# Two waits of TensorE moved from ahead of the scores into the projection of C

**Profile.** The page is one execution under the profiler, slowest core; times in us unless marked ns, Lnnn a source line. Parts: engine busy times, 40 slices in busy tenths (PEclk is TensorE's granted clock), DMA queues, the critical chain, the costliest instruction groups (busy, mean ns, idle before and its releaser), DMA issues.

```text
span 1764.4 us, 83285 instructions
## 1 busy us (share of the span) xinstructions
PE 1640.6 (93%) x36194; PEld 1341.1 (76%) x36194; DVE 1371.8 (78%) x2637; ACT 1328.4 (75%) x2398; POOL 1194.4 (68%) x1194
## 2 busy tenths in 40 slices
PE   3787999999999999999999999999999999999984
PEld 2676878778787887878787787878778787887772
DVE  4687778778787877878787887878788787877775
ACT  5876878777877877788787777878777877877761
POOL 2455576867767686776768677676867767687751
PEclk8899999999999999999999999999999999999995
DMA  7000203112031211303121120312113031211211
GB/s 168 21 23 19 81 24 87 27 41 76 22 88 29 78 35 28 89 20 89 30 82 31 33 85 19 89 30 79 34 28 87 21 89 29 62 41 28 77 53 41
DMA packets 174084, 92.98 MB, mean 53 GB/s; under 512 B 78617, under 2 KB 169498, under 8 KB 173722
## 3 DMA queue, kind: packets, MB, share of 16 engines
q1 hardware_dynamic: 172452, 87.28, 17.9%
q10 hardware_dynamic: 1270, 0.38, 0.1%
HBM read 51.43 MB, written 36.18 MB: 50 GB/s over the span
## 4 chain that ended last, share of the span: by engine, by line
PE 58%; DVE 12%; ACT 12%; POOL 11%; issue 6%; DMA 1%; SPq 0%; ACTq 0%; POOLq 0%; DVEq 0%
PE ps L1490 29%; PE ps L1545 6%; PE ps L1473 5%; PE ps L1522 4%; DVE TAP L567 4%; ACT TAP L1183 3%; PE ps L1533 3%; POOL BB L912 3%; PE ps L1560 3%; PE ps L1633 2%; POOL CC L912 2%; PE ps L1565 2%; ACT BB L1175 2%; PE ps L1613 2%; DVE BB L564 1%
## 5 line engine op out<-in xcount | busy, mean ns | idle before, releaser
L1490 PE MATMUL ps<-UT,WALL 128*128 128x260 f16 x6912 | 867.3, 275 | 34.5 <-DVE TAP L567 30.9
L1490 PEld LDWEIGHTS ps<-UT,WALL 128*128 128x128 f16 x6912 | 647.5, 98 | 159.4 <-DVE TAP L567 46.8
L912 POOL TENSOR_TENSOR BB<-BB,TAP 128x512 f32<-128x512 f32 x256 | 327.1, 1278 | 279.6 <-DVE TAP L567 274.0
L912 POOL TENSOR_TENSOR CC<-CC,TAP 128x512 f32<-128x512 f32 x256 | 326.6, 1276 | 123.8 <-DVE TAP L567 123.6
L567 DVE SCALAR_TENSOR_TENSOR TAP<-ps,PAR,TAP 128x512 f32<-128x512 f32 x544 | 403.7, 742 | 0.0
L1175 ACT ACTIVATE BB<-ps,PAR 128x512 f32<-128x512 f32 x256 | 199.2, 778 | 241.4 <-PE ps L1490 241.4
L1183 ACT ACTIVATE TAP<-ps,PAR 128x512 f32<-128x512 f32 x544 | 373.0, 686 | 0.0
L564 DVE SCALAR_TENSOR_TENSOR CC<-ps,PAR,CC 128x512 f32<-128x512 f32 x256 | 191.8, 749 | 162.1 <-ACT TAP L1183 161.6
L564 DVE SCALAR_TENSOR_TENSOR BB<-ps,PAR,BB 128x512 f32<-128x512 f32 x256 | 191.8, 749 | 94.8 <-ACT TAP L1183 88.4
L1175 ACT ACTIVATE CC<-ps,PAR 128x512 f32<-128x512 f32 x256 | 201.2, 786 | 46.3 <-PE ps L1490 44.9
L1545 PEld LDWEIGHTS ps<-CC,BB 64*64 64x64 f32 x8192 | 145.4, 134 | 70.7 <-issue 70.7
(11 more groups left out here) (174 smaller groups left out, 2128.1 us busy)
## 6 DMA issues: line engine op xcount, KB each, us to landing
yo_d<-YSB SPq DMA_DIRECT2D x256, 64.0 KB
LNU<-in_L_attn_u SPq DMA_DIRECT2D x16, 512.0 KB
yd_d<-YSB SPq DMA_DIRECT2D x256, 32.0 KB
EU<-ecs_d SPq DMA_DIRECT2D x32, 256.0 KB
YDO<-yo_d SPq DMA_DIRECT2D x128, 64.0 KB
EU<-in_L_attn_u SPq DMA_DIRECT2D x16, 512.0 KB, 4.2
out<-XRB SPq DMA_DIRECT2D x32, 256.0 KB, 2.2
YDO<-yd_d SPq DMA_DIRECT2D x30, 256.0 KB
```

Of the source, the lines that this page charges most:

```text
L912: g_.tensor_tensor(dst, dst, TAP[tile][:, :], ALU.add).then_inc(f_pool.sem, 1)
L1490: i = mm(dst, w[:, k, wp, :], utp[:, k, up, cols], start=n == 0, stop=n == KT * len(PARTS) - 1, skip_group_check=quadrant)
```

**Old kernel.**

| what | value |
|---|---|
| time, median of 3 | 1769.69 us (1768.78 to 1770.62) |
| the profiled execution's own time | 1766.25 us |
| its span | 1764.4 us |
| mean granted clock of TensorE | 0.98 |
| busy: TensorE matmul | 1640.6 us, 93% |
| busy: VectorE | 1371.8 us, 78% |
| busy: ScalarE | 1328.4 us, 75% |
| busy: GpSimd | 1194.4 us, 68% |
| 300 to 1700 us: projections waited for a VectorE tap | 15.8 us, 39 times |
| 300 to 1700 us: scores waited for GpSimd's C | 12.5 us, 29 times |

**Reference program.**

```python
xBCzA = u @ W_in.T                      # x, B, C, z, A
xBC = sum(conv_w[:, k] * xp[:, k:k + L, :] for k in range(4)) + conv_b
Y_diag = einsum('bclhn,bcshn,bhcls,bcshp->bclhp', Cc, Bc, Lmat, Xc)      # Cc.Bc are the scores
states = einsum('bclhn,bhcl,bclhp->bchpn', Bc, decay_states, Xc)
S = S * d_c + s_c                       # scan over the chunks, gives prevs
Y_off  = einsum('bclhn,bchpn,bhcl->bclhp', Cc, prevs, exp(A_cum))
x = x + (Y_diag + Y_off + D * x) * silu(z + z_bias) @ W_out.T
x = x + mxfp4(layernorm(x)) @ mxfp4(weight).T + bias
```

**Patch.** The three waits of the scores are split. The one for GpSimd's C stays with the scores. The two for their banks (`ysb` of an earlier pair, `m` of the pair before) become `scores_free`, which is called inside the projection of C (or of z or x) of the same slot, in its second half, after two of that half's six products. Where a slot has no such projection it is called in its place; where it has no scores it does nothing. No arithmetic and no order of matmuls changes.

```diff
-            def products(dst, w, utp, cols, quadrant=False):
+            def products(dst, w, utp, cols, quadrant=False, amid=None):
                 n = 0
                 for k in range(KT):
                     for wp, up in PARTS:
+                        if amid and n == 2:
+                            amid()
                         i = mm(dst, w[:, k, wp, :], utp[:, k, up, cols], start=n == 0, stop=n == KT * len(PARTS) - 1,
                                skip_group_check=quadrant)
                         n += 1
                 return i
 
-            def project(ps_tile, w, p):
+            def project(ps_tile, w, p, amid=None):
                 for half in range(2):
-                    i = products(ps_tile[:, half, 0:HALO + HT], w, UT[p], slice(half * HT, half * HT + HALO + HT))
+                    i = products(ps_tile[:, half, 0:HALO + HT], w, UT[p], slice(half * HT, half * HT + HALO + HT),
+                                 amid=amid if half else None)
                 return i
...
-            def scores(tv, e, g, out_g):
+            def scores_free(g, out_g):
+
                 pe.wait_ge(y_act.sem, y_act.after("ysb", out_g))
                 pe.wait_ge(m_dve.sem, m_dve.after("m", g - 1))
+
+            def scores(tv, e, g):
                 pe.wait_ge(f_pool.sem, f_pool.after("c", tv))
...
+                    def amid():
+                        if has_back:
+                            scores_free(gb, out_earlier(b, v))
...
-                        project(psC, WALL[:, front, 1], p).then_inc(f_pe.sem, 1)
+                        project(psC, WALL[:, front, 1], p, amid).then_inc(f_pe.sem, 1)
                     if has_back:
-                        scores(tb, eb, gb, out_earlier(b, v))
+                        scores(tb, eb, gb)
```

More of the change, by code:

```diff
@@ L1493, in products, with project_z @@
                 return i
-            def project(ps_tile, w, p):
+            def project(ps_tile, w, p, amid=None):
                 for half in range(2):
-                    i = products(ps_tile[:, half, 0:HALO + HT], w, UT[p], slice(half * HT, half * HT + HALO + HT))
+                    i = products(ps_tile[:, half, 0:HALO + HT], w, UT[p], slice(half * HT, half * HT + HALO + HT),
+                                 amid=amid if half else None)
                 return i
-            def project_z(ps_tile, w, p):
+            def project_z(ps_tile, w, p, amid=None):
                 for half in range(2):
-                    i = products(ps_tile[:, half, 0:HT], w, UT[p], slice(half * HT + HALO, half * HT + HALO + HT))
+                    i = products(ps_tile[:, half, 0:HT], w, UT[p], slice(half * HT + HALO, half * HT + HALO + HT),
+                                 amid=amid if half else None)
                 return i
@@ L1758, in body @@
                             pe.wait_ge(f_dve.sem, f_dve.after("c1", tv))
-                            project_z(psC, WALL[:, W_Z, 1], 1 - p).then_inc(a_pe.sem, 1)
+                            project_z(psC, WALL[:, W_Z, 1], 1 - p, amid).then_inc(a_pe.sem, 1)
+                        else:
+                            amid()
                     elif front == "X":
@@ L1762, in body @@
                             pe.wait_ge(f_dve.sem, f_dve.after("c1", tv - 1))
-                            project(psC, WALL[:, W_X, 1], 1 - p).then_inc(f_pe.sem, 1)
+                            project(psC, WALL[:, W_X, 1], 1 - p, amid).then_inc(f_pe.sem, 1)
+                        else:
+                            amid()
                     else:
@@ L1816, in _ @@
             tokens(pair_turn(last, NP - 1, True), 1, NG - 1)
-            scores(pair_turn(last, NP - 1, True), 1, NG - 1, NG - 3)
+            scores_free(NG - 1, NG - 3)
+            scores(pair_turn(last, NP - 1, True), 1, NG - 1)
             states(last, NP - 1, NG - 1)
```

**Estimate beforehand.** TensorE was taken to set the pace, busy 93% of the span. Of at most 23 us to gain ahead of the scores a tenth, 2 us, was taken: 1767.5 us, no change that counts, range 1753 to 1773 us.

**After the run.** Slower: a run takes 0.89% more time than it did.

The changed kernel took 1785.18 us (median of 4 runs, 1782.45 to 1789.61) against 1769.24 us: a ratio of 1.0089, with an interval of 1.0067 to 1.0110. It is slower, by 16 us. The forecast was no change.

A forecast was written before the change was run, and what follows sets the result against it.

The forecast's parts named there:

- the 0.09 us: Step from projection of C into scores: extra over transposes, 23 us in 256 pairs; doubted that waits cause it, 2 us taken.
- The two waits are met long before their new place: Eight products into the projection of C: both moved waits already met, with 0.85 us of slack, so no new stall.
- The slower case: Projections of C that themselves waited stall some 0.3 us mid-way; 13 slots add 4 us, 1774 us; slower by over 0.2%: chance 0.16.
- The term that the prediction put at nothing: Waits between full-size matmuls of the projection: met ones cost nothing; delay to later instructions was given no size.

**Why the prediction was wrong, and what the change costs.**

The main cause of the 16 us is a wait that is an instruction of its own on TensorE's queue, placed where its condition is not yet met: it holds the queue, and the next page of instructions (16 KB, 256 of them) is asked for too late. With nothing but the order of the two moved waits swapped, so that the late one is carried by a weight load and the other, long met, stands alone, the kernel took 1772.1 us instead of 1783.5, against 1769.6 before the change. So 11.4 of the 13.9 us measured there hang on which of the two waits stands alone. In the traces nearly all of it lies where a page begins: these steps took 9.2 us more than before the change, and with the order swapped 1.4 us less. With the order swapped the gaps at the ninth product were also shorter, 0.28 us instead of 0.36 us, which is worth some 2 us net. The rest, 2.5 us (interval 0.4 to 3.7 us), is the price of waiting in that place at all; with the wait for the masked product alone in the projection it was 4 us.

Point by point:

- **The waits ahead of the scores do not cause the 0.09 us by which the step into them is longer: right.** With two of the three gone, the projection of C and the scores are still 1.42 us apart, and the step from the last product into the scores has a median of 204 ns in both kernels, where products are 111 ns apart. It goes with the passage from full-size to small tiles: into the outputs, with a 128x16 tile, the step is 204 ns as well, and into full-size transposes behind two waits it is 111 ns. The Trainium skill, TensorEngine Tiling (Array Packing), Key Properties, says that changing the tiling mode drains TensorE; the traces agree for this passage, at about 0.09 us.
- **The two waits are met long before their new place, with 0.85 us to spare: the step that failed.** It was read from one slot and taken for all 256. The masked product's end, counted from the start of the projection of C, differs by pair, and the ninth product is due at 0.89 us. In the slots whose scores are of pairs 3, 11 and 12 of a block the masked product ends at 1.18, 1.02 and 1.18 us (medians, before the change and after). Between 180 us and the end 44 projections had a gap there, 42 of them in these slots, 0.36 us more than the usual step on average. With the waits put back ahead of the scores in just these three slots the kernel took 1768.8 us, ratio 1.0002: without them there is no loss. (Pair 4 ends at 1.07 us before the change; its 15 gaps in that kernel cost nothing net.) The other wait, for ScalarE's copy of the outputs (`ysb`), was met in every slot, 0.79 us or more before the projection began, and with it alone in the projection the time was 1770.4 us.
- **The slower case, in which only a projection that itself waited for its tap stalls, 13 slots of 0.3 us, 4 us: the right mechanism, with a wrong condition and count.** A tap is a part of the convolution that VectorE reads from the banks, and the projection that overwrites them waits for it. The masked product ends about 1.24 us after the end of the tap that releases the projection. So any projection that starts less than some 0.3 us after its tap stalls, waited or not: in one such slot the tap had ended 0.22 us before the projection began, and the masked product ended 1.02 us after. That gave 44 stalls, not 13, and 16.8 us of gaps. Some 11.5 us of them came back at once ahead of the scores, where TensorE had waited for GpSimd's C before (12.5 us in 29 times, now 2.4 us in 2). Net the term was 5.3 us in the trace of the change, and 2.5 to 4 us in the times of the kernels that wait there without the late pages: near the 4 us given for it, though by another count and with a part given back that was not foreseen.
- **The term that the prediction put at nothing, and the larger one, some 10 us: a late wait also delays the instructions behind it.** The queue runs ahead of the matmuls, while the prediction took a wait to be looked at when the next product is due. In the kernel with the order swapped the separate wait instruction ran a median 1.42 us before the ninth product. In the change, where it waits for the masked product, it ran only 0.46 us before it, and in 216 of 253 slots 0.04 us after the masked product ended: it held the queue in most slots, not in 44 alone, and in the 44 until after the product was due. The requests for pages moved with it. Counted in the trace of the change, 27 pages were asked for more than 2.2 us after the page before came into use (12 in the kernel before, 11 with the order swapped, 9 with the wait for the masked product alone), and 22 of these 27 requests started 1.0 to 1.7 us after the wait instruction was let go, as did only 55 of the other 261. Most of the price is paid later in the slot, in the outputs, whose small matmuls start some 7 ns apart: nine stops of 0.3 to 1.4 us there, none before. The Trainium skill, Perfetto Trace Analysis, Per-engine timelines, has the same difference: a sequencer-only instruction keeps the sequencer until its semaphores are satisfied, while a matmul or weight load waits in a wait queue and the sequencer goes on. The traces agree, by the 1.42 and 0.46 us.

That a late page is what stops the outputs rests on the place of the stops and on these counts: all nine stops of the change, and all nine of its repeat, are ahead of an instruction with which a page begins, and that instruction ran 1.2 to 1.5 us after the page had landed. What exactly makes TensorE ask for a page was not tried and stays open. The mean granted clock was 0.978 in the change and also in the swapped kernel, so it tells nothing of their difference.

What would have shown the failing step beforehand: the end of the masked product against the start of the projection of C, in each of the 16 slots of one block rather than in one. With both waits ahead of the last product, due at 1.22 us and so behind nearly every masked product, the kernel took 1766.8 us, ratio 0.9990.

**What to carry to other kernels.**

Before a wait is moved forward, measure how much ahead of its new place its condition is met in every kind of slot, from the start of the work that it interrupts; a slot with spare time says nothing of one in which the same work ends later. Where an instruction has several waits, find out in the trace which become instructions of their own, and give that place to one that is long met: the one that is likely to be late should be carried by the matmul or load itself. A stop for "issue" in a stretch of many tiny matmuls is to be read together with the queue that brings the instructions, and its cause may lie several microseconds earlier.

**What the runs showed of the hardware that was not expected.**

- In these projections TensorE's queue passed a met wait a median 1.42 us before the product behind it ran; a wait instruction of its own that was met late gave up this lead (0.46 us).
- Instructions came in pages of 16 KB, 288 in the run. The Trainium skill, Runtime: NRT & Kernel Launch, Instruction fetch mechanics, describes such blocks of 256 instructions and calls the crossing of a boundary mostly hidden. The packets here agree with the size; it was hidden but for a few short stops in the kernel before (none in the outputs), better still with both waits ahead of the last product (3.5 us less at these places), and not in the change, where it cost 9.4 us more than before.
- Two waits in one place are not alike: swapping their order in the code moved the time by 0.64% (1783.51 to 1772.11 us). Of the two, the one written last became the instruction of its own.
